# Summing edge messages feature-wise in SBUF, with the messages stationary in plain fp32

### What is the reference?

```python
edge_feat = concat([x[src], x[dst], edge_attr])          # 512 + 512 + 64
h = mish(edge_feat @ W1 + b1)
messages = mish(h @ W2 + b2)
agg = segment_sum(messages, dst, num_segments=1250)
u = mish(concat([x, agg]) @ W3 + b3)
y = x + (u @ W4 + b4)
x = layernorm(x + layernorm(y) * gamma + beta)
```

### Which lines change?

The message tile (128 edges x 128 features, plain fp32, not split) is now the stationary operand and a 128 x 42 one-hot the moving one, so the result comes out with features on partitions, 4 x 42 columns wide. VectorE adds it into `aggT` in SBUF at a column read from a register. The DRAM tensor of sums, its zeroing, its accumulating DMA, the loads back and the turning on TensorE are gone; the split into high and low parts happens once per row tile in `first_layer`. VectorE, not ScalarE, now copies the adjacency counts out in the loop; GpSimd, not ScalarE, makes the high part of the second half of W3; the last node part runs behind the last sums; loads and the turning of counts in `first_layer` are reordered.

```diff
 # edge_phase, VectorE
-            def message_high(b, half):
-                    v.tensor_copy(m_hi[:, c], m2[:, b.slot, c]).then_inc(mhi_ready, 1)
-            def message_low(b, half):
-                    v.tensor_tensor(m_lo[:, c], m2[:, b.slot, c], m_hi[:, c].bitcast(F32), ALU.subtract).then_inc(mlo_ready, 1)
...
-                    v.tensor_scalar(oh_winr[:, b.slot, e, :], iota_src[:, 0:P], relT[:, e, i], None, ALU.is_equal).then_inc(
-                        oh_ready, 1 if e + 1 < b.tiles() else TE - e)
+                    v.tensor_tensor(oh_dst[:, b.slot, :, :], iota_src[:, 0:W].rearrange("p (c w) -> p c w", c=1).to_broadcast([P, TE, W]),
+                                    relT[:, :, i].to_broadcast([P, TE, W]), ALU.is_equal).then_inc(oh_ready, 1)
...
-                    v.tensor_copy(agg_sb[:, b.slot, :], ps_agg[:, :]).then_inc(agg_evac, 1)
+            def add_sums(b):
...
+                    row = v.value_load(base_i[0:1, bass.ds(b.number(), 1)], min_val=0, max_val=NP)
+                    v.tensor_tensor(aggT[:, :, bass.ds(row, W)], ps_agg[:, 0:KD * W].rearrange("p (k w) -> p k w", k=KD),
+                                    aggT[:, :, bass.ds(row, W)], ALU.add).then_inc(agg_added, 1)
 # edge_phase, GpSimd
-                    g.dma_start(agg_dram[bass.ds(row, W), :], agg_sb[0:W, b.slot, :], accum_op=ALU.add).then_inc(agg_summed, 16)
 # edge_phase, TensorE
             def sums(b):
                 if b.real():
-                    pe.wait_ge(oh_ready, b.count(TE))
-                    pe.wait_ge(mlo_ready, b.count(2))
+                    pe.wait_ge(oh_ready, b.count(1))
+                    pe.wait_ge(m2_ready, b.count(2))
                     if b.at(-1).real():
-                        pe.wait_ge(agg_evac, b.at(-1).count(1))
-                    for k in range(b.tiles()):
-                        for i, m in enumerate((m_hi, m_lo)):
-                            last = t.matmul(ps_agg[:, :], oh_winr[:, b.slot, k, :], m[:, cols(k)], start=(k == 0 and i == 0),
-                                            stop=(k == b.tiles() - 1 and i == 1))
+                        pe.wait_ge(agg_added, b.at(-1).count(1))
+                    for f in range(KD):
+                        for e in range(b.tiles()):
+                            last = t.matmul(ps_agg[:, f * W:(f + 1) * W], m2[:, b.slot, e * D + f * P:e * D + (f + 1) * P], oh_dst[:, b.slot, e, :],
+                                            start=(e == 0), stop=(e == b.tiles() - 1))
                     last.then_inc(agg_ready, 1)
...
 # prepare, ScalarE
-            def clear_sums(r):
-                act.dma_start(agg_dram[r * P:(r + 1) * P, :], zeros).then_inc(zero_agg, 16)
+            def clear_sums(c0, c1):
+                half = (c1 - c0) // 2
+                a.copy(agg_flat[:, c0:c1].rearrange("p (q n) -> p q n", q=2),
...
 # first_layer, SyncE, ScalarE, TensorE
-                sp.dma_start(ag[:, cols(r)], agg_dram[r * P:(r + 1) * P, :]).then_inc(row_in[r], 16)
...
-                    act.wait_ge(T_ready, r + 1)
-                    a.copy(slot(Ta_hi, r), ps_Ta[r % 2][:, :]).then_inc(hi_ready, 1)
+                    a.copy(by_chunk(Ta_hi, r), aggT[:, :, r * P:(r + 1) * P]).then_inc(hi_ready, 1)
...
-                    turned(ps_Ta[r % 2], ag[:, cols(r)], T_ready)
```

More of the change, by code:

```diff
@@ L29 @@
 DROWS = NP + P
+ZP = 3
 W = 42
 NQ = 3
+NW = NP + W
 NC = 427
@@ L175, in gnn @@
         edge_sems, edge_numbers = [], top.enter_context(ExitStack())
-        adj_summed, agg_summed = edge_sums = [sem("edge_" + n) for n in ("adj_summed", "agg_summed")]
+        adj_summed, agg_added, edges_done = edge_sums = [sem("edge_" + n) for n in ("adj_summed", "agg_added", "edges_done")]
         def edge_sem(name):
@@ L188, in gnn @@
             ea_parts, ea_low = sb("ea_parts", [P, BE], F32R, edges), sb("ea_low", [P, BE], F32R, edges)
+            adj_sb = sb("adj_sb", [P, 2, NC], F32, edges)
+            oh_win = sb("oh_win", [P, 2, TE, P], F16, edges)
+            keyT = sb("keyT", [P, TE, NB], F32, edges)
+            sb("edge_gap", [P, 2], F32, edges)
+            with ExitStack() as lows:
+                xT_lo = sb("xT_lo", [P, R, D], F32R, lows)
+            aggT = sb("aggT", [P, KD, NW], F32, edges)
             oh_src = sb("oh_src", [P, 2, TE, NC], F16, edges)
-            agg_sb = sb("agg_sb", [P, 2, D], F32, edges)
             relT = sb("relT", [P, TE, NB], F32, edges)
@@ L261, in prepare @@
         (z_ready, iota_ready, pass_known, ident_ready, b_in, b2_in, b3_in, idx_in, pad_set, dve, w_hi_ready, w_lo_ready, idx_tr, idx_ready, t_ready, hi_ready,
-         lo_ready, m_out, p_evac, q_evac, z_evac, w2_in, w2_split, w2_low, w3_in, w3_split, w3_low, xT_out, turn) = [
+         lo_ready, m_out, p_evac, q_evac, z_evac, w2_in, w2_split, w2_low, w3_in, w3_split, w3_low, xT_out, turn, agg_clear) = [
             prep_sem("prep_" + n) for n in (
@@ L265, in prepare @@
                 "idx_ready", "t_ready", "hi_ready", "lo_ready", "m_out", "p_evac", "q_evac", "z_evac", "w2_in", "w2_split",
-                "w2_low", "w3_in", "w3_split", "w3_low", "xT_out", "turn")]
+                "w2_low", "w3_in", "w3_split", "w3_low", "xT_out", "turn", "agg_clear")]
         w_in = [prep_sem(f"prep_w_in{k}") for k in range(KD + 1)]
@@ L452, in clear_counts @@
                               zeros[:, 0:NC].rearrange("p (q n) -> p q n", q=1).to_broadcast([P, NQ, NC])).then_inc(zero_out, 16)
-            def clear_sums(r):
-                act.dma_start(agg_dram[r * P:(r + 1) * P, :], zeros).then_inc(zero_agg, 16)
+            def clear_sums(c0, c1):
+                half = (c1 - c0) // 2
+                a.copy(agg_flat[:, c0:c1].rearrange("p (q n) -> p q n", q=2),
+                       zeros[:, 0:half].rearrange("p (q n) -> p q n", q=1).to_broadcast([P, 2, half])).then_inc(agg_clear, 1)
             for k in range(KD):
@@ L482, in prepare_scalar @@
             act.wait_ge(w2_in, 48)
[L483 to L490, removed]
+            for r in range(KD):
+                a.copy(w2_hi[:, r, :], w2_raw[:, r, :]).then_inc(w2_split, 1)
+            a.copy(wc_hi[:, :], wc_raw[:, :]).then_inc(w2_split, 1)
+            act.wait_ge(xT_out, 32)
+            act.wait_ge(m_out, 2 * R)
+            act.sem_inc(turn, 1)
+            clear_sums(R * D, KD * NW)
+            for r in range(R):
+                if r >= ZE:
+                    act.wait_ge(m_out, 2 * R + r - ZE + 1)
+                    act.sem_inc(turn, 1)
+                clear_sums(r * D, (r + 1) * D)
         def prepare_tensor(pe):
@@ L577, in edge_phase @@
                 "x2_evac", "dve", "pre_ready", "sig1", "atan1", "t1_ready", "h1_ready", "hi_ready", "lo_ready", "x2_ready",
-                "sig2", "atan2", "t2_ready", "m2_ready", "mhi_ready", "mlo_ready", "oh_ready", "adj_ready", "adj_evac",
-                "agg_ready", "agg_evac", "ea_hi", "ea_ready", "shifted", "turn",
+                "sig2", "atan2", "t2_ready", "m2_ready", "oh_ready", "adj_ready", "adj_evac",
+                "agg_ready", "ea_hi", "ea_ready", "shifted", "turn",
                 "pass_free", "key_ready", "zx_out", "zx_ready")]
@@ L713, in one_pass @@
                 pool.sem_inc(turn, 1)
[L714 to L717, removed]
             pool.sem_inc(pass_free, 1)
-            passes(pool, one_pass)
+            return passes(pool, one_pass)
         def keys(dve_, p):
@@ L776, in x2_of @@
                         parts_stored(dve_)
+                    if c == 0 and b.at(-2).real():
+                        dve_.wait_ge(m2_ready, b.at(-2).count(2))
                     dve_.wait_ge(x2_ready, b.count(TE, c + 1))
@@ L814, in count_one_hots, with one_hots @@
                         key_ready, 1 if e + 1 < b.tiles() else TE - e)
-            def one_hots(b, e):
-                if b.real() and e < b.tiles():
-                    if e == 0 and b.at(-2).real():
+            def one_hots(b):
+                if b.real():
+                    if b.at(-2).real():
                         dve_.wait_ge(agg_ready, b.at(-2).count(1))
@@ L858, in step, with node_part @@
                 x2_of(s, 2)
-                message_low(s.at(-2), 1)
                 x2_of(s, 3)
+            def node_part(r, count):
+                dve_.wait_ge(zx_out, count)
+                dve_.sem_inc(turn, 1)
+                v.tensor_tensor(Z[r][:, :], ps_z[r], b3[:, :], ALU.add).then_inc(zx_ready, 1)
             def one_pass(p):
@@ L873, in last_messages @@
                         v.tensor_tensor(m2[:, last.slot, c], x2[:, last.slot, c], m2[:, last.slot, c], ALU.mult).then_inc(m2_ready, 1)
-                    def last_low(i):
-                        c = half_of_last(i)
-                        dve_.wait_ge(mhi_ready, last.count(2, i + 1))
-                        v.tensor_tensor(m_lo[:, c], m2[:, last.slot, c], m_hi[:, c].bitcast(F32), ALU.subtract).then_inc(mlo_ready, 1)
-                    def node_part(r):
-                        dve_.wait_ge(zx_out, p * ZE + (r + 1))
```

(174 more changed lines are left out.)

135 lines of the change are left out of this document (52 added, 83 removed).

### Where does the old version spend its time?

The page is one execution under the profiler, slowest core; times in us unless marked ns, Lnnn a source line. Parts: engine busy times, 40 slices in busy tenths (PEclk is TensorE's granted clock), DMA queues, the critical chain, the costliest instruction groups (busy, mean ns, idle before and its releaser), DMA issues. The chain is left out here.

```text
span 1300.4 us, 19267 instructions
## 1 busy us (share of the span) xinstructions
PE 1235.7 (95%) x6012; PEld 981.3 (75%) x6012; DVE 1018.8 (78%) x1799; ACT 852.0 (66%) x772; POOL 668.0 (51%) x482
## 2 busy tenths in 40 slices
PE   6997999999999999999999999988799987999998
PEld 5775777777777777777777777767587776888886
DVE  3426899999999999999999999876776258757444
ACT  2307999999999999999999999848432102312210
POOL 0057778787788778888888888244400000111000
PEclk8998999999999999999999999989899997999999
DMA  9998877877877788776777887796100620000001
GB/s 291 326 327 179 160 150 160 164 150 145 148 157 156 151 161 163 151 146 139 157 155 156 163 153 145 189 356 263 61 1 1 224 66 1 17 2 2 1 26 56
DMA packets 107195, 182.54 MB, mean 140 GB/s; under 512 B 34994, under 2 KB 44512, under 8 KB 106872
## 3 DMA queue, kind: packets, MB, share of 16 engines
q0 software_dynamic: 70704, 105.14, 42.2%
q1 hardware_dynamic: 29336, 64.35, 14.5%
q10 hardware_dynamic: 7088, 12.20, 2.9%
HBM read 140.68 MB, written 40.78 MB: 140 GB/s over the span
## 5 line engine op out<-in xcount | busy, mean ns | idle before, releaser
L230 POOL DMA_INDIRECT w_raw<-q_dram,idx_all x172 | 336.8, 1958 | 61.5 <-issue 48.0
L1082 PE MATMUL ps_x<-wA_hi,hT_hi 128*128 128x512 f32 x668 | 275.0, 412 | 1.3 <-DVE hT_lo L769 1.3
L1082 PE MATMUL ps_x<-wA_hi,hT_lo 128*128 128x512 f32 x668 | 263.8, 395 | 0.0
L1082 PE MATMUL ps_x<-wA_lo,hT_hi 128*128 128x512 f32 x668 | 263.7, 395 | 0.0
L230 POOL DMA_INDIRECT w_raw<-p_dram,idx_all x176 | 180.0, 1023 | 120.3 <-DMA q_dram<-x 61.8
L1082 PEld LDWEIGHTS ps_x<-wA_hi,hT_hi 128*128 128x128 f32 x668 | 125.3, 188 | 46.8 <-issue 16.4
L1082 PEld LDWEIGHTS ps_x<-wA_hi,hT_lo 128*128 128x128 f32 x668 | 125.2, 187 | 30.7
L1082 PEld LDWEIGHTS ps_x<-wA_lo,hT_hi 128*128 128x128 f32 x668 | 125.3, 188 | 26.6
L778 DVE TENSOR_TENSOR x<-ps_x,b 128x512 f32<-128x512 f32 x167 | 113.8, 682 | 26.1 <-PE ps_x L1082 26.1
L1770 POOL TENSOR_TENSOR tmp_n<-X,gam 128x512 f32<-128x512 f32 x10 | 13.9, 1394 | 228.4 <-DVE t_be L1855 183.6
L762 DVE TENSOR_TENSOR h<-ps_x,h 128x1024 f32<-128x1024 f32 x84 | 98.2, 1207 | 4.1 <-ACT h L948 4.1
(11 more groups left out here) (270 smaller groups left out, 2797.2 us busy)
## 6 DMA issues: line engine op xcount, KB each, us to landing
ea_raw<-in_eaT SPq DMA_DIRECT2D x88, 128.0 KB, 4.7
adj_dram<-adj_sb POOLq DMA_DIRECT2D x42, 210.2 KB, 9.6
adj_dram<-agg_sb ACTq DMA_DIRECT2D x11, 640.5 KB, 13.2
U_lo<-adj_dram SPq DMA_DIRECT2D x10, 640.0 KB, 9.5
adjT_dram<-adjT_sb SPq DMA_DIRECT2D x10, 640.0 KB, 9.8
adjT_rest<-adjT_dram SPq DMA_DIRECT2D x7, 640.0 KB, 9.6
w_raw_g<-in_w SPq DMA_DIRECT2D x4, 1024.0 KB, 7.8
agg_dram<-agg_sb POOLq DMA_DIRECT2D x42, 84.0 KB, 3.7
```

The lines of the kernel that those rows point to most:

```text
L230: g.indirect_dma_start(G[:, slot, c * D:(c + 1) * D], None, rows, bass.IndirectOffsetOnAxis(ap=idx_all[:, i:i + 1], axis=0), **op).then_in ...
L1082: last = t.matmul(ps_x2[c % 2][:, :], h[:, b.slot, e], w[:, k, :], start=(k == 0 and i == 0), stop=(k == KD - 1 and i == 2))
```

### How long did it take before?

| what | before |
|---|---|
| median of 3 timed runs | 1296.58 us (1302.98, 1296.42, 1296.58) |
| span of the profiled execution, which has no other time of its own | 1300.4 us |
| TensorE matmul busy | 1235.7 us, 95% |
| VectorE busy | 1018.8 us, 78% |
| ScalarE busy | 852.0 us, 66% |
| GpSimd busy | 668.0 us, 51% |
| granted TensorE clock, mean | 0.978 of full speed |
| first and last start of the edge-attribute products of `first` | 99.7 and 804.8 us |
| first and last start of the sums' products | 158.7 and 845.2 us |

### Faster or slower?

Run time went up by 7.0%.

With the change the kernel takes 1388.39 us (median of 4 runs, 1386.53 to 1391.31) against 1297.34 us before: 1.070 of the time before, 95% interval 1.067 to 1.073. It is slower by 91 us, beyond the range of the prediction.

The account below looks back on a forecast made before the run. TensorE was taken to bound the edge loop, with VectorE close behind. Terms of 7 - 10 - 2 - 2 - 1 = -8 us gave 1289 us, range 1272 to 1335 us.

Parts of the forecast that it names:

- strongest rival: Edge loop: plain fp32 loads hold 0.105 us a record, loop 63 us more, kernel about 1345 us; slower given 0.30.
- the twelve turns: Price source for the loop's sums: twelve 42-column turns with a 128-wide fp32 load, 0.94 us, 0.064 us apart.
- TensorE bounds the loop, and what VectorE sheds buys nothing: 42 edge steps: TensorE busy all 17.20 us, VectorE 16.74 us; what VectorE sheds buys no time by itself.
- A plain fp32 product is two records, and the weight load sets their pace: Sums of a block: 16 plain fp32 products make 32 records; moving columns would take 0.035 us, so the load paces.
- A record costs 0.064 us, so a block costs 0.18 us more and the loop 7 us: Edge loop: 32 records at 0.064 us make 2.05 us a block against 1.87 us; 42 blocks cost 7 us more.
- The way to the other side: Edge loop: plain fp32 loads hold 0.105 us a record, block 3.4 us, loop 63 us more, about 1345 us; slower 0.30.
- the sums' way through DRAM: Behind the loop: sums in SBUF, add and split covered by the last node part; 10 of 12 us gained.
- the turns left out: Behind the loop: 40 turns less of the sums, 4.8 us of work, perhaps half let through by ScalarE; 2 us gained.
- the drain: Drain: loses the split before its last sums, 2 us gained.
- the preparation: Preparation: less zeroing traffic, 1 us gained.

### Why was the prediction wrong?

The prediction was 1289 us, slightly faster; the kernel took 1388.39 us. The range ended at 1335 us, below the 1345 us that the prediction itself gave for its strongest rival. The main cause of the measured outcome: TensorE bounds the edge loop, and the sums of a block, now 16 plain fp32 products, need 32 loads of 128 weight columns, each of which holds TensorE for 0.109 us. That is 3.49 us a block, where eight f32r products of 512 columns took 1.87 us. The step at full clock grew from 17.34 to 19.02 us. With one load a product instead of two (f32r, low part left out) the sums took 1.70 us, the step 17.23 us, and the kernel 1293.45 us, a little under the kernel before. With half of the columns loaded the sums took 1.99 us; with twice the columns moving they took 3.53 us, as good as unchanged. The second cause is TensorE's clock, which fell to 1.2 GHz 14 times in the loop and cost 23 us of the 86 us that the loop grew by.

The rows of weight loads (mean ns of one behind the busy us): of the kernel before a product in f32r, the turns of the loop, and the twelve turns that the prediction took its price from; then the plain products of the changed kernel, and those with half of the columns loaded.

```profile
L1082 PEld LDWEIGHTS ps_x<-wA_hi,hT_hi 128*128 128x128 f32 x668 | 125.3, 188 | 46.8 <-issue 16.4 <-DVE x L778 0.3
...
L1040 PEld LDWEIGHTS ps_x<-ident,w_raw 128*128 128x128 f32 x672 | 77.2, 142 | 15.0 <-DVE h L762 8.1 <-DMA w_raw<-q_dram,idx_all 1.5
...
L521 PEld LDWEIGHTS ps_idx<-ident,h 42*128 42x128 f32 x12 | 0.8, 139 | 0.2 <-issue 0.2
...
L1020 PEld LDWEIGHTS ps_agg<-oh_dst,m 128*128 128x128 f32 x1336 | 157.5, 194 | 4.4 <-issue 0.7
...
L1020 PEld LDWEIGHTS ps_agg<-oh_dst,m 128*64 128x64 f32 x1336 | 81.0, 138 | 16.1 <-issue 16.1
```

The steps of the prediction, one by one:

- *TensorE bounds the loop, and what VectorE sheds buys nothing.* It held. TensorE was busy in all of a step before and after, and VectorE's 3 us less a step bought nothing.
- *A plain fp32 product is two records, and the weight load sets their pace.* It held, in both halves: 1336 records for 668 products, and the pace followed the loaded columns and not the moving ones.
- *A record costs 0.064 us, so a block costs 0.18 us more and the loop 7 us.* This is the step that failed: the price of a weight load. It was taken from twelve turns (transposes against the identity) with 42 moving and 128 loaded columns. A turn's load is not a product's load: in the trace of before the rows of the twelve turns and of the loop's turns read 139 and 142 ns with 128 columns, and those of the loop's f32r products 188 ns. With plain products the load of 64 columns reads 138 ns and that of 128 columns 192 ns (median), so a turn loads 128 columns in the time in which a product loads 64. The row that could have shown it was there, the 188 ns load of an f32r product, but it lies under 512 moving columns and so does not show as a pace. Measured: 0.109 us, 1.6 us more a block. For the 38 blocks summed within the loop that is 62 us, and 6 us more for the four behind it.

  The Trainium skill, "TensorE: Matmul & The Clock Gate", section "LDWEIGHTS (loading the stationary operand)", puts a load at the number of its columns over 1.2, in ns, whatever the rows: an estimate of 107 ns for 128 columns and 53 for 64. By that rule 32 loads make 3.4 us a block. The traces of products agree for 128 columns, with 0.109 us (plain fp32) and 0.106 us (f32r); for 64 columns they have 0.062 us, somewhat more; and the twelve turns, with 128 columns loaded and 0.064 us apart, do not follow it.
- *The way to the other side: the pace stays at 0.105 us, the loop costs 63 us more, 1345 us.* That was the mechanism that came true, with the right size (0.109 us), and it was given less than a third. Its 1345 us was still 43 us short: 23 us for the clock, 7 us for gains set against it that came smaller, 5 us for the pace of 0.109 instead of 0.105 us, and some 7 us by which the medians lie further apart than the profiled executions. The 0.105 us is half of 0.21 us, the distance between two starts of the 16 records at half clock; 3.78 us over 16, the busy time that stands beside it, would be 0.24 us, as the last records' latencies are in it.
- *The clock* had no term in the sum: it was taken to stay at full speed in the loop. It fell to 1.2 GHz 14 times, each time 3.1 to 3.7 us after the sums' start, at 1.66 us a fall, 23 us in all. With the same products spread over the step there was no fall, and the kernel took 1369.46 us; with twice the moving columns there was none either, 1367.09 us. In the profiled executions the loop took 767.2 and 767.5 us in these two, against 791.1 us. What in the stretch of sums made the clock fall, and why in 14 steps of 38, stays open.
- *10 us from the sums' way through DRAM, 2 us from the turns left out, 2 us from the drain, 1 us from the preparation.* The first block started 2.2 us sooner. The first product with the sums came 7.8 us sooner behind the last node part, but 2.9 us of this reached the end, and what the turns gave is in there too. In the drain the sums cost 6.1 us more while it grew by 3.5 us, so the rest of it gained 2.6 us. About 8 us in all instead of 15. These are differences between two single executions, and in part no larger than the spread from one kernel to the next: in four kernels that differ from the changed one in the sums of the loop alone, the first block started at 98.0 to 100.2 us (99.7 us before) and the stretch behind the last node part took 446.4 to 451.2 us (452.0 us before). So the gain at the start is not shown. At the first product with the sums TensorE still idled 3.09 us, for the low part of the second half of W3. That the 5.51 us subtraction beside GpSimd's additions, and the counts' turns now inside the loop of node products, took the rest back is argued from the timeline and was not isolated.

Sum of it, between the spans 1300.4 and 1384.8 us: start -2.2, loop +86.0 (23 of it the clock), behind the loop +0.6.

### What carries over to other kernels?

Swapping the operands of a narrow product trades moving columns for weight loads: count the loads, each at its own 0.11 us for 128 columns, and count them twice in plain fp32; moving columns that take less time than the load are free, as 84 instead of 42 were here. Price a load from products of the same kind, never from transposes, and look at what it would be without the wide product that hides it. Where TensorE is the bound, a change that empties every other engine can still lose, and a long stretch of load-bound products can cost the clock as well: here spreading them between wide products kept it, and so did moving twice the columns.

### What did the runs show of the hardware?

- A transpose's load of 128 fp32 columns reads 139 to 142 ns, and twelve transposes with 42 moving columns started 0.064 us apart; a product's load of 128 columns reads 188 to 194 ns and paces at 0.106 to 0.109 us, in f32r as in plain fp32. The load of 64 columns in plain fp32 reads 138 ns and paces at 0.062 us.
- TensorE's clock can fall to 1.2 GHz while the profile shows TensorE without any idle time (3.40 us busy of the 3.40 us at half clock, and busy all through the 3.2 us ahead of them). What went before were 3.1 to 3.5 us of 42-column products, and in some cases the first of the transposes behind them. This happened in 14 steps of 38, at 1.66 us each. With 84 columns, with half of the columns loaded, with one load a product, or with the stretch broken up, the clock did not fall at the sums in any of the 38 steps of the profiled execution.
- A VectorE operation on two SBUF operands took 5.51 us instead of 0.68 to 1.45 us beside a row of GpSimd's additions of 1.3 us each. The kernel before has one of this kind, too, of 6.98 us, and each of the four kernels made from the changed one has one, of 5.71 to 7.38 us, so this is not new with the change.
